# A graph-attention edge loop: the order of TensorE's, VectorE's and ScalarE's work inside one slot

### Which function is being tuned?

```python
alpha = jax.nn.leaky_relu(a_src[src] + a_dst[dst], 0.2)
amax = jax.ops.segment_max(alpha, dst, num_segments=N)
ex = jnp.exp(alpha - amax[dst])
denom = jax.ops.segment_sum(ex, dst, num_segments=N)
msg = h[src] * (ex / (denom[dst] + 1e-16))[:, :, None]
out = jax.ops.segment_sum(msg, dst, num_segments=N)
```

### What was edited?

TensorE's slot begins with `node_max` and the two `turn_oh`, and `turn` follows them; `turn_max` stands after `total(1)` instead of after `total(3)`. ScalarE loads the registers of `take_asrc` in a stage of its own, ahead of `exps`. On VectorE the register load (`blocks`) no longer stands ahead of `weigh([0])` but a slot earlier, ahead of `accumulate([0])`; `accumulate([0])` and `accumulate([1])` stand later, among the last stages, and the stages of the maxima of the last edges (`last_marks`, `last_max`, `last_max_part`) are put between the others.

```diff
+                def asrc_regs(t, r, n):
+                    row["upto"] = act.value_load(btab[:, bass.ds(t * RW + RW - 1, 1)], min_val=1, max_val=NWIN)
+                    row["b"], row["off"] = row_regs(act, regs_d, t)
                 def take_asrc(t, r, n):
-                    upto = act.value_load(btab[:, bass.ds(t * RW + RW - 1, 1)], min_val=1, max_val=NWIN)
-                    _, off = row_regs(act, regs_d, t)
-                    act.wait_ge(landed, upto)
+                    off = row["off"]
+                    act.wait_ge(landed, row["upto"])
...
                 slots(act, NBATCH, PH, [
-                    (2, scale_old), (2, exps), (0, take_asrc), ...
+                    (2, scale_old), (0, asrc_regs), (2, exps), (0, take_asrc), ...
...
                 slots(pe, NBATCH, PH, [
-                    (0, turn), (1, node_max), (1, turn_oh(0)), (1, turn_oh(1)), (2, total(0)), (2, total(1)), (2, total(2)), (2, total(3)),
-                    (0, turn_max), (2, total(4)), (2, total(5)), (1, spread)])
+                    (1, node_max), (1, turn_oh(0)), (1, turn_oh(1)), (0, turn), (2, total(0)), (2, total(1)), (0, turn_max),
+                    (2, total(2)), (2, total(3)), (2, total(4)), (2, total(5)), (1, spread)])
...
                 slots(dve, NBATCH, EIR, [
                     (0, edge_marks), (0, scan_marks), (2, with_dst), (2, alpha), (2, less_max), (2, bounded),
-                    (0, one_hot(0)), (0, one_hot(1)), (0, shift_bias), (2, blocks),
+                    (0, one_hot(0)), (0, one_hot(1)), (0, shift_bias),
                     (2, weigh([0])), (3, accumulate([2])), (2, weigh([1])), (2, weigh([2])), (1, presence), (2, zeroed), (2, rescale),
-                    (1, candidates), (0, scan), (1, of_superstep), (1, with_adst), (1, leaky), (1, running), (1, final), (1, before),
-                    (1, node_max_part(0)), (2, accumulate([0])), (1, change), (1, node_max_part(1)), (1, node_max_part(2)), (1, node_max_part(3)),
-                    (2, accumulate([1])), (0, last_marks), (0, last_max), (0, last_max_part(0)), (0, last_max_part(1)),
-                    (0, last_max_part(2)), (0, last_max_part(3))])
+                    (1, candidates), (0, scan), (1, of_superstep), (1, with_adst), (0, last_marks), (1, leaky), (1, running), (1, final),
+                    (1, before), (1, node_max_part(0)), (1, change), (1, node_max_part(1)), (1, node_max_part(2)), (0, last_max),
+                    (1, node_max_part(3)), (0, last_max_part(0)), (1, blocks), (2, accumulate([0])), (0, last_max_part(1)),
+                    (2, accumulate([1])), (0, last_max_part(2)), (0, last_max_part(3))])
```

More of the change, by code:

```diff
@@ L673, in scale_old @@
                     act.activation(so[:, r % 2], dfm[:, r % 2], ACT.Exp).then_inc(a_so, 1)
+                row = {}
+                def asrc_regs(t, r, n):
+                    row["upto"] = act.value_load(btab[:, bass.ds(t * RW + RW - 1, 1)], min_val=1, max_val=NWIN)
+                    row["b"], row["off"] = row_regs(act, regs_d, t)
                 def take_asrc(t, r, n):
-                    upto = act.value_load(btab[:, bass.ds(t * RW + RW - 1, 1)], min_val=1, max_val=NWIN)
-                    _, off = row_regs(act, regs_d, t)
-                    act.wait_ge(landed, upto)
+                    off = row["off"]
+                    act.wait_ge(landed, row["upto"])
                     own(act, gate_act)
@@ L708, in take_adst @@
                 def take_adst(t, r, n):
-                    b, _ = split_regs(act, regs_d)
+                    b = row["b"]
                     wait_for(act, p_de, t - 1)
@@ L743, in _ @@
                 slots(act, NBATCH, PH, [
-                    (2, scale_old), (2, exps), (0, take_asrc), (0, copy_mask), (1, copy_oht(0)), (1, copy_oht(1)),
+                    (2, scale_old), (0, asrc_regs), (2, exps), (0, take_asrc), (0, copy_mask), (1, copy_oht(0)), (1, copy_oht(1)),
                     (0, one_hots), (0, one_hots_out), (1, one_hots_f32), (0, take_adst)])
```

### What did one profiled run look like?

One profiled execution on the slowest core, in us unless ns is written; L12 is line 12 of the kernel. 1 busy time (PEld: TensorE's weight loads), 2 busy tenths in 40 slices (PEclk: granted clock), 3 DMA queues, 4 the chain that ended last, 5 costly groups with the idle time before them and its releaser, 6 DMA issues. The chain is left out here.

```text
span 1926.8 us, 43575 instructions
## 1 busy us (share of the span) xinstructions
PE 1441.7 (75%) x11515; PEld 1131.4 (59%) x11515; DVE 1321.4 (69%) x4196; ACT 974.4 (51%) x2663; POOL 923.8 (48%) x992
## 2 busy tenths in 40 slices
PE   5635777767667677667676767785936999999997
PEld 4524666656566666556565656642934667666665
DVE  6545787878778888788878888769872455445445
ACT  4654666666666666667666667613651211221121
POOL 0275766666666676666666666033002432232211
PEclk9866888888888888888888888887557999999999
DMA  6353433333333343333333334051486632233300
GB/s 210 112 144 85 111 101 97 100 96 96 97 92 97 92 104 91 89 99 97 97 92 97 100 88 102 2 185 34 110 149 210 185 88 56 95 98 83 103 6 7
DMA packets 136386, 192.53 MB, mean 100 GB/s; under 512 B 53461, under 2 KB 103488, under 8 KB 136124
## 3 DMA queue, kind: packets, MB, share of 16 engines
q0 software_dynamic: 46400, 128.83, 25.0%
q1 hardware_dynamic: 89276, 62.03, 12.0%
q10 hardware_dynamic: 576, 0.39, 0.1%
HBM read 164.75 MB, written 35.61 MB: 104 GB/s over the span
## 5 line engine op out<-in xcount | busy, mean ns | idle before, releaser
L663 POOL DMA_INDIRECT G<-table,srcs x784 | 748.0, 954 | 371.5 <-issue 218.7
L809 PE MATMUL bank<-x_sb,oh 128*128 128x264 f32 x1968 | 528.1, 426 | 5.9 <-DVE acc L1048 3.8
L809 PEld LDWEIGHTS bank<-x_sb,oh 128*128 128x128 f32 x1968 | 410.7, 217 | 83.9 <-issue 6.5
L1025 DVE TENSOR_TENSOR x_sb<-G,bank 128x1024 f32<-128x1024 f32 x246 | 292.3, 1216 | 72.2 <-issue 67.4
L767 PE MATMUL bank<-ident,scm 128*96 128x128 f32 x82 | 24.5, 299 | 372.3 <-ACT scm L682 372.3
L1628 ACT ACTIVATE G<-bank,b1s 128x465 f32<-128x465 f32 (+1 forms) x128 | 85.7, 669 | 384.2 <-PE bank L1601 384.2
L720 ACT ACTIVATE dist<-iota_n,drel 128x128 bf16<-128x128 f32 x820 | 248.6, 396 | 0.0
L767 PEld LDWEIGHTS bank<-ident,scm 128*96 128x96 f32 x82 | 10.4, 127 | 378.2 <-issue 378.2
L1569 POOL DMA_INDIRECT out<-ohT,tabs x64 | 67.8, 1059 | 282.5 <-DVE ohT L1681 270.0
L704 ACT COPY ohT<-bank 128x768 bf16<-128x768 bf16 x164 | 123.1, 802 | 116.1 <-PE bank L778 116.1
L1048 DVE TENSOR_TENSOR acc<-acc,bank 128x264 f32 x246 | 105.0, 427 | 88.4 <-PE bank L809 80.1
(11 more groups left out here) (263 smaller groups left out, 2535.0 us busy)
## 6 DMA issues: line engine op xcount, KB each, us to landing
G<-table,srcs POOLq DMA_INDIRECT x784
acc<-in_L_ffn_w SPq DMA_DIRECT2D x8, 1024.0 KB, 7.6
table<-hrow SPq DMA_DIRECT2D x49, 132.0 KB, 1.7
rows_d<-G SPq DMA_DIRECT2D x7, 899.5 KB, 13.0
out<-rows_d SPq DMA_DIRECT2D x1, 6250.0 KB
rows_d<-acc SPq DMA_DIRECT2D x6, 1024.0 KB, 8.4
G<-in_x SPq DMA_DIRECT2D x3, 1664.0 KB, 17.0
w1f<-in_L_ffn_w SPq DMA_DIRECT2D x4, 1024.0 KB, 5.3
```

Of the source, the lines that this page charges most:

```text
L663: pool.indirect_dma_start(Gf2[:, o:o + ROW], None, table, bass.IndirectOffsetOnAxis(srcs[:, w * SUB + j:w * SUB + j + 1], 0)).then_inc(s_g ...
L809: mm = pe.matmul(bAG[(r + u) % 2][:, 0:ROW], oh[:, r % 2, j, :], W[:, j * ROW:(j + 1) * ROW], start=(s == 0), stop=(s == SUB - 1))
L1025: dve.tensor_tensor(W4[:, u * SUB:(u + 1) * SUB].rearrange("p s h g -> p (s h) g")[:, :, 0:HC], g, e.unsqueeze(2).to_broadcast([P, SUB * H ...
```

### How fast was the old version?

| what | before |
|---|---|
| time, median of 3 runs (lowest to highest) | 1932.93 us (1927.35 to 1935.43) |
| the profiled execution: its own time / its span | 1928.53 us / 1926.8 us |
| granted TensorE clock over the span, mean | 0.866 of full |
| busy share: TensorE, VectorE, ScalarE, GpSimd | 75%, 69%, 51%, 48% |
| from 300 to 1200 us: slots, and time of one | 65, 13.85 us |
| mean of `last_marks` (L873), `change` (L1005), `last_max` (L916), first cast of `last_max_part` (L924) | 309, 175, 258, 235 ns |
| mean of `node_max_part` 1, 2, 3 (L945, L947, L949) | 188, 178, 183 ns |

### What was expected?

Bound by edge addition, VectorE's list to the first accumulation, last sums and spread: 9.89 + 1.1 + 0.1 + 2.85 = 13.95 us a slot against 13.85. Predicted 1938 us, 8 times in 10 between 1880 and 2000 us.

### Did it help?

The edit cost 1.5% of the run time.

The changed kernel takes 1958.16 us (median of 4 runs, 1955.02 to 1964.38) against 1931.95 us before: a ratio of 1.0147, 95% interval 1.0129 to 1.0165, so 26 us slower. The prediction was 1938 us. The profiled execution took 1964.38 us, with a span of 1962.6 us, 35.8 us more than the span before; it was the longest of the four.

The account below looks back on a forecast made before the run.

Parts of the forecast that it names:

- seven small operations: VectorE operations the change puts ahead of the first accumulation: 1.53 us by their means, some 1.1 us when interleaved (estimate).
- the removed 4.0 us block: TensorE's standstill per slot until ScalarE has copied the source terms; without it the first sums can start about 3 us earlier.
- the new path: Edge loop: edge addition, VectorE's list down to the first accumulation, last sums, spread; 13.95 us a slot, nearer 13.8 without bias.
- three of its terms: On the slot's path: seven VectorE operations 1.1 us, register load moved 0.1 us, last sums and spread 2.85 us.
- the slot before: Edge loop of the unchanged kernel: a slot taken as 13.85 us, repeating 82 times.
- the moved load: VectorE's register load: leaves the weighing (-0.87 us), returns before the first accumulation (about +1.0 us), entered as 0.1 us.
- The forecast of nearly no difference: Whole edge loop: slots of 13.95 or nearer 13.8 us against 13.85, so 0 to 8 us over the loop.
- its worse tail: TensorE's clock: if new idle stretches lower it in the last sums, 1 us a slot is lost, about 2015 us.
- The strongest way to the faster side: VectorE: interleaved operations fill dependence gaps almost wholly and the load is hidden; 0.8 us off a slot, about 1870 us.

### Why the prediction came out as it did

The main cause of the slowdown is the place of VectorE's first accumulation (`accumulate([0])`). The last third of TensorE's sums (`total(4)` and `total(5)`) write the PSUM bank that this accumulation reads, so they wait for it; the change put it behind seven small operations and a register load. With that one accumulation moved back up, ahead of the load and of six of the seven, and all else of the change kept, the kernel took 1839.88 us against 1958.16 us with the whole change and about 1935 us before. The rest of the change is thus worth some 95 us, and the late accumulation costs some 118 us. The larger part of the 118 us hangs on the load: with the accumulation left late and only the load moved behind it, to the end of VectorE's list, the kernel took 1880.06 us, 78 us less than with the whole change.

- The prediction said that most of what the removed 4.0 us block gains would come back as other TensorE waits; that was right. Per slot TensorE's wait for the source terms went from 4.0 to about 0.5 us, and in its place came 1.7 us for the first accumulation, 0.7 us for the scan and 0.6 us for the weighing (106.7, 45.9 and 37.5 us in 62 slots).
- It named the new path: edge addition (`with_dst`), VectorE's list down to the first accumulation, last sums, `spread`. That was right: with the load off this path the kernel took 1880.06 us, and with the load at another place on it, ahead of the weighing as before, 1942.51 us, close to the whole change.
- It put this path at 13.8 and 13.95 us without and with the step that adds the bias (its terms add up to 13.94); the undisturbed slots took 13.85 and 14.0 us. That the sum came so close is in part luck, because three of its terms missed and cancelled. In one undisturbed slot with the bias step, beside the slot before that the prediction read, the seven operations added some 0.5 us in place of 1.1 (estimate: what the other two terms leave of the 10.90 us from the edge addition to the end of the accumulation), the moved load some 0.5 in place of 0.1 (1.27 us of standing ahead of the accumulation came, 0.74 ahead of the weighing went), and from the end of the accumulation to the next edge addition passed 3.09 us in place of 2.85.
- The forecast of nearly no difference, 0 to 8 us over the loop, was too low against 26 us, because of two terms. The first is the slot before: 13.85 us came from dividing 900 us by 65, a rough count; counted from one edge addition to the next, the median is 13.65 and the mean 13.77 us. So the undisturbed slot grew by some 0.27 us (13.85 and 14.0, against 13.65), about 21 us over 78 slots, and not by 0 to 0.1 us.
- The second is TensorE's clock, which the prediction priced as its worse tail, 1 us in each slot. It came in part: in 17 of 77 slots of the profiled execution the last sums took 2.6 to 3.7 us instead of 2.02, 21 us in all; in one of these slots, with 3.49 us, the granted clock was 0.57. With extra matmuls in the two waits ahead of them no such slot was left, and the kernel took 1955.20 us: 21 us over the kernel before in place of 26. The profiled spans with and without them lie 14.5 us apart, so what the clock costs an ordinary execution stays open, between some 3 and 15 us.
- The strongest way to the faster side, that interleaving would hide the small operations and the load, came for half of the operations' time (0.5 us in place of 1.1) and not for the load: VectorE stood the whole 1.27 us ahead of the accumulation.

With VectorE's old list and TensorE's and ScalarE's new order the kernel took 1921.38 us: the sums start some 2.3 us earlier in the slot, and yet only 13 us were gained and the median slot stayed at 13.65 us. TensorE gave part of the start back in clock: the first sums took 3.88 us in the median in place of 2.04, and in one such slot the granted clock was 0.50 (1.2 GHz) through them. Kept busy by extra matmuls the same kernel took 1896.98 us, with a median slot of 13.18 us; how much of what was still missing lies in the clock stays open. The Trainium skill, page "TensorE: Matmul & The Clock Gate", section "A second HAM failure mode: psum-queue depth-cycling", tells of a kernel of bf16 matmuls over PSUM banks in turn, in which TensorE idled briefly between groups of matmuls, again and again, and its clock went back and forth between its two levels. The traces here agree: with waits of 0.50 and 1.49 us ahead of the first sums the granted clock fell from 1.00 to 0.50.

### What carries over to other kernels?

When one engine's long idle block is removed, follow the loop once round with the new order and look for the buffer whose reader has moved back: here a bank's reader began 10.43 us into the slot, and 8.74 us with its place and the load's put right, and that undid all that the earlier start had won. A register load is best put where its engine would wait anyway: one load, moved off the path, took the kernel from 1958.16 to 1880.06 us. Take the slot time from the starts of one operation over many slots, with its median, before a difference of tenths is added up.

### What did the runs show of the hardware that was not expected?

- A load of six register values took 0.81 us itself in every kernel here (median), and cost 0.70 to 1.27 us of standing, by what followed (medians): 0.70 and 0.82 us ahead of operations with fixed addresses, 0.84 to 0.92 ahead of the weighing and 1.27 ahead of the accumulation, whose addresses come from registers. Of the 1.27 us some 0.3 stood there without the load too (0.32 in the slot with the load at the end of the list).
- Slots with only short waits had the lower clock too: with waits of 0.50 and 1.49 us ahead of the first sums it was 0.50 through them, where the kernel before had one wait of 4 us and a clock of 0.58 behind it. Extra matmuls that nobody reads, in these waits, brought time back: 1921.38 to 1896.98 us.
